# Last query tile 1 normalised by ScalarE and Pool instead of VectorE

**Trace summary.** The page is one execution under the profiler, slowest core; times in us unless marked ns, Lnnn a source line. Parts: engine busy times, 40 slices in busy tenths (PEclk is TensorE's granted clock), DMA queues, the critical chain, the costliest instruction groups (busy, mean ns, idle before and its releaser), DMA issues.

```text
span 443.2 us, 7041 instructions
## 1 busy us (share of the span) xinstructions
PE 424.8 (96%) x2547; PEld 265.5 (60%) x2547; DVE 278.4 (63%) x404; ACT 309.9 (70%) x386; POOL 364.4 (82%) x251
## 2 busy tenths in 40 slices
PE   5999999999999999999999999999999999988993
PEld 4674566666566766656676655657666565744542
DVE  2866566565567656556665655667565656769666
ACT  4246787877878687787867878697777778756620
POOL 4508867999989898898889988898998997898644
PEclk9999999999999999999999999999999999989997
DMA  6730203020120202111030201202030100100011
GB/s 216 211 96 0 75 1 109 2 75 9 43 68 0 87 1 69 42 43 43 1 109 1 86 1 50 61 1 84 1 110 0 52 12 3 61 0 13 0 61 47
DMA packets 19374, 21.54 MB, mean 49 GB/s; under 512 B 3340, under 2 KB 16524, under 8 KB 19340
## 3 DMA queue, kind: packets, MB, share of 16 engines
q1 hardware_dynamic: 19052, 20.04, 14.5%
q10 hardware_dynamic: 288, 1.05, 0.6%
HBM read 19.79 MB, written 1.29 MB: 48 GB/s over the span
## 4 chain that ended last, share of the span: by engine, by line
PE 91%; DVE 4%; issue 2%; DMA 1%; ACT 1%; POOL 0%; POOLq 0%; SPq 0%; DVEq 0%; ACTq 0%
PE heads L612 25%; PE st L597 20%; PE aux L513 10%; PE aux L538 10%; PE aux L558 9%; PE aux L656 5%; PE heads L513 5%; PE aux L621 3%; DMA wqk_raw<-in_L_xattn_W_ks 1%; DVE piece L926 1%; PE st L580 1%; PE aux L504 1%; PE st L635 0%; PE st L633 0%; PE st L558 0%
## 5 line engine op out<-in xcount | busy, mean ns | idle before, releaser
L397 POOL TENSOR_TENSOR ksum<-ksum,probs 128x1024 f32<-128x1024 f32 x84 | 200.1, 2382 | 32.3 <-ACT probs L810 25.8
L810 ACT ACTIVATE probs<-st 128x1024 f32<-128x1024 f32 x128 | 124.4, 1024 | 73.4 <-PE st L597 65.5
L933 DVE TENSOR_REDUCE piece<-aux 128x1 f32<-128x512 f32 x114 | 74.6, 686 | 84.2 <-PE aux L558 84.2
L612 PE MATMUL heads<-probs,v 128*64 128x512 f32 x512 | 118.2, 600 | 0.0
L820 ACT ACTIVATE st<-seed 128x1024 f32<-128x1024 f32 x116 | 115.7, 1029 | 1.1 <-DMA seed<-maxima 1.1
L926 DVE TENSOR_REDUCE piece<-aux 128x2 f32<-128x1024 f32 x63 | 77.1, 1224 | 19.2 <-PE aux L558 19.2
L612 PEld LDWEIGHTS heads<-probs,v 128*64 128x64 f32 x512 | 33.4, 136 | 64.4 <-issue 48.6
L558 PE MATMUL aux<-k_hi,q_hi 64*128 64x512 f32 x240 | 54.3, 443 | 3.5 <-DVE negrow L971 1.7
L597 PE MATMUL st<-q_hi,k_hi 64*128 64x512 f32 x256 | 52.2, 397 | 0.0
L597 PE MATMUL st<-q_hi,k_lo 64*128 64x512 f32 x256 | 51.8, 394 | 0.0
L597 PE MATMUL st<-q_lo,k_hi 64*128 64x512 f32 x256 | 51.7, 393 | 0.0
(11 more groups left out here) (120 smaller groups left out, 643.4 us busy)
## 6 DMA issues: line engine op xcount, KB each, us to landing
seed<-maxima SPq DMA_DIRECT2D x15, 512.0 KB, 3.5
wqk_raw<-in_L_xattn_W_qs SPq DMA_DIRECT2D x16, 128.0 KB, 2.6
wqk_raw<-in_L_xattn_W_ks SPq DMA_DIRECT2D x16, 128.0 KB, 2.6
wv_raw<-in_L_xattn_W_vs SPq DMA_DIRECT2D x8, 256.0 KB, 3.7
wo_raw<-in_L_xattn_fc_w SPq DMA_DIRECT2D x16, 128.0 KB, 2.1
ctx_raw<-in_ctx SPq DMA_DIRECT2D x3, 512.0 KB, 5.8
y<-in_x ACTq DMA_DIRECT2D x1, 512.0 KB, 3.8
ctx_raw<-in_ctx ACTq DMA_DIRECT2D x1, 512.0 KB, 5.0
```

The lines of the kernel that those rows point to most:

```text
L397: eng.tensor_tensor(ksum[n % 2][:, :, :], left[:, :, :], probs[c % 4][:, :, :], ALU.add).then_inc(ksum_done, 1)
L612: last = nc.tensor.matmul(heads[head * DH:(head + 1) * DH, :], v[n // 2 % 2][:, kt, at:at + DH], probs[c % 4][:, head, :], start=(kt == 0) ...
L810: nc.scalar.activation(probs[c % 4][:, :, :], st[c % 2][:, :].rearrange("p (h q) -> p h q", h=2), ACT.Exp).then_inc(exp_done, 1)
L933: nc.vector.tensor_reduce(piece[n % 2][:, half, head:head + 1, qt], sweep_bank(s, head), AX.X, ALU.max, negate=True).then_inc(piece_done, 1)
```

**Starting point.**

| what | before |
| --- | --- |
| time, median of 3 runs | 444.68 us (444.64 to 446.51) |
| profiled execution: its own time | 444.96 us |
| its span | 443.2 us |
| PE busy | 424.8 us (96%) |
| Pool busy | 364.4 us (82%) |
| ScalarE busy | 309.9 us (70%) |
| VectorE busy | 278.4 us (63%) |

**Task.**

```python
attn = jax.nn.softmax(jnp.einsum('bqhd,bkhd->bhqk', qh, kh) / temperature, axis=-1)
out = jnp.einsum('bhqk,bkhd->bqhd', attn, vh).reshape(B, Lq, N_HEAD * V_DIM) @ fc_w + fc_b
x = out + residual
mu = jnp.mean(x, axis=-1, keepdims=True)
var = jnp.mean(jnp.square(x - mu), axis=-1, keepdims=True)
return (x - mu) * jax.lax.rsqrt(var + LN_EPS) * ln_g + ln_b
```

**Modification.** For query tile 1 of the last four, ScalarE copies the sums from PSUM into `y`. VectorE takes the tile's statistics from that copy and does nothing more on it. Pool does the rest in three operations (subtract and scale, gain, bias), with the small operations of tiles 2 and 3 between them. VectorE still does tiles 0, 2 and 3. The stores stay in the order of the tiles; the second waits for Pool.

```diff
-            for t in range(QT):
-                eng.wait_ge(ln_done, t + 1)
+            for t, (finished, count) in enumerate(((ln_done, 1), (ln_second, 1), (ln_done, 2), (ln_done, 3))):
+                eng.wait_ge(finished, count)
                 eng.dma_start(out_tiles[1][:, t, :], y[:, QT + t, :]).then_inc(stored, 16)
...
+            def finish_rows(t):
+
+                eng.wait_ge(rows_kept, 1)
+                eng.wait_ge(rstd_done, t + 1)
+                eng.tensor_scalar(y[:, t, :], y[:, t, :], meanvar[:, t, 0:1], rstd[:, t:t + 1],
+                                  ALU.subtract, ALU.mult).then_inc(scaled_first, 1)
+                deviation(t + 1)
+                eng.wait_ge(scaled_first, QT + 1)
+                eng.tensor_tensor(y[:, t, :], y[:, t, :], g_row[:, :], ALU.mult).then_inc(gained_first, 1)
+                deviation(t + 2)
+                eng.wait_ge(gained_first, QT + 1)
+                eng.tensor_tensor(y[:, t, :], y[:, t, :], b_row[:, :], ALU.add).then_inc(ln_second, 1)
...
-            for t in range(QT, B * QT):
-                deviation(t)
+            deviation(QT)
+            deviation(QT + 1)
+            finish_rows(QT + 1)
...
+            eng.wait_ge(aux_done, USE["row", 1] + 1)
+            nc.scalar.activation(y[:, QT + 1, :], last_rows(1)[:, 0:D], ACT.Copy).then_inc(rows_kept, 1)
...
-                if t >= QT:
+                if t == QT + 1:
+                    eng.wait_ge(rows_kept, 1)
+                elif t >= QT:
                     eng.wait_ge(aux_done, USE["row", t - QT] + 1)
-                rows = y[:, t, :] if t < QT else last_rows(t - QT)[:, 0:D]
+                rows = y[:, t, :] if t < QT or t == QT + 1 else last_rows(t - QT)[:, 0:D]
                 nc.vector.bn_stats(stats[:, t, :], rows).then_inc(stats_done, 1)
...
-                eng.wait_ge(centred, t - QT + 1)
+                eng.wait_ge(centred, max(t - QT, 1))
...
-                centre(QT + t)
-                if t:
-                    scale_rows(QT + t - 1)
-            scale_rows(B * QT - 1)
+                if t != 1:
+                    centre(QT + t)
+                if t == 2:
+                    scale_rows(QT)
+            scale_rows(QT + 2)
+            scale_rows(QT + 3)
```

More of the change, by code:

```diff
@@ L244, in build @@
         centred, ln_done = sem("centred"), sem("ln_done")
+        rows_kept, ln_second = sem("rows_kept"), sem("ln_second")
         scaled_first, gained_first, ln_first = sem("scaled_first"), sem("gained_first"), sem("ln_first")
```

**Outcome.** The edit cost 0.52% of the run time.

The changed kernel took 446.94 us (median of 7 runs, 446.6 to 448.83), the kernel before 444.68 us (median of 7, 444.06 to 446.51). The ratio is 1.0052, 95% interval 1.003 to 1.0075: slower by 2.3 us. The runs of each kernel fall into two groups: 444.06 to 444.68 and 445.94 to 446.51 before, 446.6 to 447.28 and 448.34 to 448.83 after. Between the lower groups, and between the upper ones, the means differ by 2.5 and 2.4 us.

What follows compares the result with a forecast made beforehand. The prediction took Pool's serial chain in the tail, then the stores queued behind tile 1's, to set the end. It added +1.9 us and +0.8 us of contention to +2.7 us, 447.3 us, range 446.1 to 448.4.

Steps and rivals of the forecast that it cites:

- TensorE doesn't matter here; VectorE then the last store set the end before: In the tail: TensorE fills 96% of the span, but VectorE's work on four tiles, ending at 440.88 us, then the last store set the end.
- Taking two operations off VectorE: VectorE's path in the tail: two operations of nearly half a microsecond go, and VectorE would be done some 0.8 us earlier.
- The copy is hidden: ScalarE's copy of tile 1 fits before VectorE comes to that tile.
- Pool becomes the path: Pool in the tail: after tile 1's 1/sqrt, three large operations (2.84 us) and two pairs (1.66) end near 442.0 us.
- The stores of tiles 2 and 3 queue behind tile 1's: End of the tail: 0.33 us per store, the last going out near 442.6 us instead of 440.9, 1.7 us later.
- The forecast's further 0.1 to 0.3 us for three stores close together: End of the tail: three stores that follow closely may add 0.1 to 0.3 us.
- Contention of VectorE's scalings with Pool's large operations, 0.8 us: Tail: three scalings, 0.49 us each, fall on large Pool operations; up to 1.4 us more, about half to two thirds counted.
- The other terms, 1.7 and 0.2 us: Tail without contention: last store issued 1.7 us later, plus closely following stores (0.1 to 0.3 us); together +1.9 us.
- The other side: Tail: scalings don't block Pool, stores overlap in flight, only 1.7 us stay; 446.4 us, within 0.5% (chance of same 0.34).

**Why the prediction held, with one term mis-sized.**

**Main cause of the outcome.** The change moved tile 1's work from an engine that does it in two operations of 0.48 us to one that needs 2.9 us in three, and it put these three (subtract and scale, gain, bias) into the one queue that also gives the 1/sqrt for tiles 2 and 3. The tail, from VectorE's first statistics of the last four tiles to the end of the span, grew from 8.49 to 10.71 us. With Pool's three operations left out, it fell to 7.50 us, below that of the kernel before. So Pool's part cost 3.2 us, the relief of VectorE gave back 1.0, and 2.2 us stayed, which is nearly the difference of the medians (446.94 against 444.68 us).

**TensorE doesn't matter here; VectorE then the last store set the end before.** Right. TensorE's last product ended 1.15 us into the tail in both kernels, and Pool's 1/sqrt of tile 1 began 1.88 us into it after the change and 1.89 before; the whole difference of 2.22 us arises behind that.

**Taking two operations off VectorE would be worth about 0.8 us if nothing took their place.** Right in kind, a little small: with Pool's three operations left out it was 0.99 us of tail, or 0.94 us by VectorE's own end.

**The copy is hidden.** Right. With ScalarE's copy alone the tail was 8.53 us, against 8.49, and VectorE never waited for it.

**Pool becomes the path.** Right. The forecast let Pool run 5.4 us from its 1/sqrt of tile 1 to the end of the bias, from the durations of the same operations on the first batch; it ran 438.07 to 443.67, 5.60 us. Pool ended 7.48 us into the tail, where VectorE had ended at 6.17 before: 1.31 us of the loss, 1.12 by the forecast.

**The stores of tiles 2 and 3 queue behind tile 1's.** Right, and somewhat larger than 0.67 us: they went out at 443.70, 444.08 and about 444.6, so the last one was issued 0.9 us behind Pool's end, where before it went out with VectorE's end. With 1.31 that makes the 2.2 us. The queue is not the whole of these 0.9 us: VectorE, which waited for Pool's last 1/sqrt, ended tile 3 only at 443.95, 7.76 us into the tail against 6.17 before, so without any queue 1.6 us of the loss would still be there. With the store of tile 1 moved behind tile 2's, one place of the queue was gone and the tail fell by 0.47 us, to 10.24. The forecast's further 0.1 to 0.3 us for three stores close together showed up in their issue and not in flight: from the last issue to the end of the span went 2.3 us in both kernels.

**Contention of VectorE's scalings with Pool's large operations, 0.8 us.** This is the term that was mis-sized: it came to 0.4 us. The forecast took it that Pool is the one held, in each of three encounters, up to 1.4 us in all. The trace shows the three encounters, and Pool held only in the first: VectorE's scaling began at 438.96, Pool's subtract-and-scale at 439.07, and took 1.46 us instead of the 1.23 that it took undisturbed on the first batch's rows. In the other two Pool's gain (441.30) and bias (442.95) began ahead of VectorE's scalings (441.37, 443.02); Pool's took 0.72 us, as undisturbed, and VectorE's took 0.94 and 0.93 instead of 0.48. Pool was held once more, in a small operation, which the forecast did not count as something that could be held: the sum of variance and eps for tile 3 began at 441.98, within VectorE's scaling that ran to 442.31, and took 0.37 us instead of 0.19. That is 0.23 + 0.18, some 0.4 us on Pool's chain.

It takes the meeting, and not the operation alone: with both 1/sqrt moved ahead of the gain, the same scaling of tile 2 met none of Pool's large operations and took 0.48 us, while the one of tile 3 met the gain and took 0.94. What VectorE lost in the changed kernel was not on the path: its last scaling ended at 443.95, when SyncE was still issuing the stores of tiles 1 and 2, and tile 3's store went out near 444.6.

The other terms, 1.7 and 0.2 us, make 1.9, and came to 1.8. Without the 0.4 us of contention Pool's 5.60 us would have been 5.2, 0.2 less than the forecast's 5.4; the stores added 0.9 where the forecast had 0.6 and 0.2. With 0.4 that is the 2.2 us of the trace. So these other terms came out near their sum partly by luck, one too large and one too small. The sum with 0.8 (447.3 us) came 0.4 us above the measured 446.94.

**The other side: Pool not held, the stores overlapping in flight, 1.7 us, 446.4 us.** Its two conditions came true in part: nothing was lost in flight, and two of Pool's three large operations were not held. It missed the 0.4 us of contention and the spacing of the stores' issues, and so the measured time lies between it and the forecast.

The Trainium skill, page "SBUF — State Buffer", section "Who interferes with whom", says that a VectorE instruction with two SBUF inputs contends with a GpSimd instruction that reads SBUF, and that "Issue order, not op shape, decides who blocks." The encounters of this tail agree (1.46 and 0.37 us for Pool where it came second, 0.94 and 0.93 us for VectorE where it did). Two meetings in the kernel before fit less well, if recorded starts are taken for the order of issue. Pool's subtract-and-scale at 394.48 is recorded ahead of VectorE's sum at 394.61 and was nevertheless the one held, 2.27 us. The same holds for these two rows; the same operation on Pool took 0.74 us at 378.72:

```profile
402.77 1.80 POOL L380 TENSOR_TENSOR wo_lo<-wo_raw,wo_hi 128x256 fp32r<-128x256 f32 x1
...
402.80 2.86 DVE L1010 TENSOR_TENSOR ksum<-ksum,probs 128x1024 f32<-128x1024 f32 x2
```

So the order of the recorded starts tells who is held in this tail, but not everywhere.

The Trainium skill, page "Perfetto Trace Analysis", section "GPSIMD Engine Instruction", advises to treat a GPSIMD instruction's recorded span as unreliable and to use the distance from start to start. In this tail the two agree: 439.07 to 440.51 is 1.44 us, beside a recorded 1.46.

**Could another order have saved the change?** Not the two that were run. With only the stores of tiles 1 and 2 exchanged the tail was 10.24 us. With both 1/sqrt ahead of the gain and the stores in the order in which the tiles are ready, it was still 9.88 us, 1.39 above the kernel before.

**What to carry to other kernels.**

Before work is moved to an idle engine, write down what else stands in that engine's queue and who waits for it: here Pool had gaps in the tail, but VectorE's next two tiles needed its small operations, and three large ones among them delayed everything behind. Compare the whole chain on the new engine with the time that is freed on the old: 2.9 us were put in to take 1.0 out, since Pool needs three operations where VectorE needs two, and each is slower. Issue stores in the order in which their data will be ready; one late tile in front of a finished one cost 0.47 us.

The Trainium skill, page "GPSIMD Engine Reference", section "Performance versus the Vector engine", puts an elementwise sum of two tensors on GpSimd at 1.96 times VectorE's time; in the kernel before the same 128 x 1024 sum took 2.38 us on Pool and 1.22 us on VectorE, a ratio of 1.95.

**What was unexpected.**

Which engine is held changed from one encounter to the next. Twice in one tail VectorE began its scaling 0.07 us behind Pool's operation, and VectorE and not Pool lost some 0.46 us; where Pool began 0.11 us behind VectorE, Pool lost 0.23. But at 402.77 us Pool was recorded 0.03 us ahead and lost 1.06. Whether the offset decides it, or also the operations that meet, was not tested.

The runs of one kernel fall into two groups some 2 us apart, and the profiles show where that can come from. TensorE waits 1.7 us for the maxima's row near 392 us and once more, 0.8 to 1.9 us, ahead of 403. Behind one of these waits its granted clock falls to the lower of its two levels (0.50, that is 1.2 GHz) for some 3 us, but not always behind the same, and in two executions behind neither. Windows of the kernel before and then of the changed one; the columns are the stretch, its length, the busy time of TensorE, weight load, VectorE, ScalarE and Pool, the granted clock, DMA share and GB/s:

```profile
390.00:395.00 5.00, 3.27 (x21) 2.27 (x19) 4.09 (x7) 2.43 (x3) 4.84 (x6) 0.84 0.00 0
395.00:400.00 5.00, 5.00 (x26) 2.17 (x26) 3.54 (x6) 4.27 (x5) 3.21 (x3) 0.82 0.00 0
400.00:405.00 5.00, 3.87 (x29) 2.67 (x27) 4.83 (x6) 4.48 (x6) 4.66 (x4) 1.00 0.00 0
```

```profile
395.00:400.00 5.00, 5.00 (x34) 2.36 (x32) 4.83 (x7) 4.88 (x7) 4.84 (x4) 1.00 0.00 0
400.00:405.00 5.00, 3.10 (x21) 2.38 (x17) 4.83 (x6) 3.68 (x4) 4.92 (x5) 0.79 0.00 0
405.00:410.00 5.00, 5.00 (x27) 2.03 (x28) 2.77 (x5) 1.45 (x2) 4.76 (x5) 0.87 0.11 26
```

In the first the dip lies between 390 and 400 us, in the second between 400 and 410, and the tail of the second starts 1.5 us later. All six profiled executions sort by this dip. The code up to the start of the tail is the same in all six kernels. The stretch from Pool's operation on `o_lo` near 377 us to the start of the tail was:

| execution | dip | Pool's `o_lo` | tail starts | between |
| --- | --- | --- | --- | --- |
| ScalarE's copy added to the kernel before, nothing else | none | 377.47 | 434.37 | 56.9 us |
| both 1/sqrt ahead of Pool's gain, tile 1 stored last | none | 376.84 | 433.72 | 56.9 us |
| Pool's three operations left out | early | 376.77 | 434.10 | 57.3 us |
| kernel before | early | 377.00 | 434.71 | 57.7 us |
| changed kernel, tile 1 stored behind tile 2 | late | 377.53 | 435.96 | 58.4 us |
| changed kernel | late | 377.74 | 436.19 | 58.5 us |

So in these executions the stretch with a late dip was 1.5 us longer than without one, and with an early dip 0.4 to 0.8 us longer. The two executions with a late dip (448.83 and 448.00 us) lie in the upper groups of their kernels, the others in or near the lower. This is one execution of each kernel; what picks the place of the dip, and where the differences near 377 us (up to 1.0 us) come from, was not tested.
